# Seam between a mixture of experts and the next attention: the first batch's expert rows gathered and added inside the experts' last groups

## The diff under test

`place` also counts the rows that each expert has from the first batch, and `end_first` says where the blocks that hold those end. GpSimd peels the last two groups out of its loop and mixes their gathers with the 16 gathers of the first batch, each of which waits for `end_first` of its expert; they land in parts of buffers that are free earlier (`landed_in`). VectorE peels its last group and adds three tiles after each of its four blocks, and the last four tiles behind it. In `finish`, `s_over` is waited for only by GpSimd ahead of its gathers of batch 1 and by VectorE behind the first batch's maxima; memory rows, mask and the ffn's down weights are all loaded after the first batch's last add. GpSimd does the first batch's second normalization after 14 gathers in place of 20. The buffer `identr` is shared by both stages, and some buffers of `finish` are allocated in another order.

```diff
+        pfirst, first_blk = ps("pfirst", [P, E]), one_e
...
+            eng.matmul(pfirst[:, :], ones16[:, :], cum16[:, TPB - 1, :], start=True, stop=True).then_inc(s_count, 1)
...
-            eng.tensor_copy(endb[:, :], end[:, :])
+            eng.tensor_copy(endb[:, 0:E], end[:, :])
+            for less in (1, 2):
+                eng.tensor_scalar_add(endb[:, E - 1 + less:E + less], end[:, E - 1:E], -float(less * GB))
...
+            eng.wait_ge(s_count, 2)
+            link(eng.tensor_scalar(first_blk[:, :], pfirst[:, :], -1.0 / P, (P - 1) / 2 / P, ALU.mult, ALU.add))
+            link(eng.tensor_scalar(first_blk[:, :], first_blk[:, :], ROUND, -ROUND, ALU.add, ALU.add))
+            link(eng.tensor_tensor(first_blk[:, :], first_blk[:, :], nblk[:, :], ALU.subtract))
+            link(eng.tensor_tensor(end_first[:, :], end[:, :], first_blk[:, :], ALU.add))
...
-def used_groups(eng, endb):
-
-    end = eng.value_load(endb[0:1, E - 1:E], min_val=T * K // P, max_val=NBLK)
-    return eng.snap((end + GB - 1) // GB, min_val=T * K // P // GB, max_val=NBLK // GB)
-
-
-def each_group(eng, begin, groups, one):
-
-    least, four = T * K // P // GB, 4
+def used_groups(eng, endb, less=0):
+
+    end = eng.value_load(endb[0:1, E - 1 + less:E + less], min_val=T * K // P - less * GB, max_val=NBLK - less * GB)
+    return eng.snap((end + GB - 1) // GB, min_val=T * K // P // GB - less, max_val=NBLK // GB - less)
+
+
+def each_group(eng, begin, groups, one, short=0):
+
+    least, four = T * K // P // GB - short, 4
...
-        raw_rows = [W.raw_gu[:, :, :].rearrange("p c f -> p (c f)")[:, bass.ts(n, D)] for n in range(NWB * DC * 2 * I // D)] + [W.raw_d[:, n, :] for n in range(NWB * 2)]
+        raw_gu = W.raw_gu[:, :, :].rearrange("p c f -> p (c f)")
+        gu_rows = [[raw_gu[:, bass.ts(n * 3 + m, D)] for m in range(3)] for n in range(NWB)]
+        b61, b62, b63 = [n % NWB for n in range(E - NWB, E)]
+
+
+        landed_in = [held[:, 0, :], held[:, 1, :], held[:, 2, :], *gu_rows[b61], W.raw_d[:, b61 * 2, :], W.raw_d[:, b61 * 2 + 1, :],
+                     *gu_rows[b62], *gu_rows[b63], W.raw_d[:, b62 * 2, :], W.raw_d[:, b62 * 2 + 1, :]]
...
-            for u in range(2):
-                eng.wait_ge(s_y[u], groups * 32 + 16)
-            eng.sem_inc(s_over, 1)
...
-            ends = [eng.value_load(endb[0:1, E - K + k:E - K + k + 1], min_val=E - K + k + 1, max_val=NBLK) for k in early]
+            ends = [eng.value_load(end_first[0:1, E - K + k:E - K + k + 1], min_val=E - K + k, max_val=NBLK) for k in early]
...
+            before_last = used_groups(eng, endb, 2)
...
-            eng.wait_ge(W.s_low_gu, E * 2)
-            eng.wait_ge(W.s_low_d, E * 2)
-            for k in early:
+
+            for n in range(2):
+                i = eng.snap(before_last + (n + 1), min_val=least + 1, max_val=NBLK // GB)
+                eng.tensor_copy(idx_last[n][:, :], blk_tok[:, bass.ds(i * GB, GB)]).then_inc(s_last, 1)
+
+            def gather_last(n, u):
+                i = eng.snap(before_last + (n + 1), min_val=least + 1, max_val=NBLK // GB)
+                eng.wait_ge(s_g[u], i * 16)
+                peX.wait(eng, (i - 1) * GB + u, "xT")
+                apart(eng, s_apart)
+                eng.indirect_dma_start(xg[:, u, :].bitcast(F32), None, h_dram, bass.IndirectOffsetOnAxis(ap=idx_last[n][:, u:u + 1], axis=0)).then_inc(s_g[u], 16)
+
+            def gather_early(k):
                 eng.wait_ge(s_y[0], (ends[k] + 1) // 2 * 16 + 16)
                 eng.wait_ge(s_y[1], ends[k] // 2 * 16 + 16)
                 apart(eng, s_apart)
@@ -1308,13 +1332,36 @@
                     n = k * TPB + i
                     if n >= AHEAD:
                         eng.wait_ge(s_early[n % AHEAD], n // AHEAD * 16)
-                    if n >= len(raw_rows):
-                        m = n - len(raw_rows)
-                        dveE.wait(eng, 0, f"k{m // TPB}_{m % TPB}")
                     apart(eng, s_apart)
-                    eng.indirect_dma_start(raw_rows[n % len(raw_rows)], None, y_dram, bass.IndirectOffsetOnAxis(ap=slot8[:, i, k:k + 1], axis=0)).then_inc(s_early[n % AHEAD], 16)
+                    eng.indirect_dma_start(landed_in[n], None, y_dram, bass.IndirectOffsetOnAxis(ap=slot8[:, i, k:k + 1], axis=0)).then_inc(s_early[n % AHEAD], 16)
+
+            def split(experts):
+                eng.wait_ge(W.s_low_gu, experts * 2)
+                apart(eng, s_apart)
+
+            eng.wait_ge(s_last, 2)
+            gather_last(0, 0)
+            gather_last(0, 1)
+            dveD.wait(eng, FC - 1, "words")
+            gather_early(0)
+            gather_last(0, 2)
+            split(E - 2)
+            gather_early(1)
+            gather_last(0, 3)
+            gather_early(2)
+            gather_last(1, 0)
+            eng.wait_ge(W.s_low_d, (E - 2) * 2)
+            gather_early(3)
+            split(E - 1)
+            gather_last(1, 1)
+            gather_early(4)
+            split(E)
+            for k in early[5:]:
+                if k == K - 1:
+                    eng.wait_ge(W.s_low_d, E * 2)
+                gather_early(k)
             for u in range(GB):
-                eng.wait_ge(s_g[u], (groups + 1) * 16)
+                eng.wait_ge(s_g[u], (groups + (u < 2)) * 16)
...
+            def blocks(i, first, beside=None):
                 before = begun(eng, i * GB - 2) if first else eng.snap(kept, min_val=0, max_val=E - NWB)
                 for u in range(GB):
                     before = one(i * GB + u, u, before, first)
+                    if beside is not None:
+                        beside(u)
...
-            each_group(eng, begin, used, group)
-
+            last = used_groups(eng, endb, 1)
+            each_group(eng, begin, last, group, 1)
+
+            dveE.start(eng)
+
+            def add_early(ns):
+                for n in ns:
+                    k, i = divmod(n, TPB)
+                    eng.wait_ge(s_early[n % AHEAD], (n // AHEAD + 1) * 16)
+                    if k > 0:
+                        dveE.wait(eng, 0, f"k{k - 1}_{i}")
+                    dveE.done(eng.scalar_tensor_tensor(X[:, i, :], landed_in[n], w8[:, i, k:k + 1], X[:, i, :], ALU.mult, ALU.add), f"k{k}_{i}")
+
+            ADDS = 3
+            blocks(last, False, lambda u: add_early(range(u * ADDS, u * ADDS + ADDS)))
             dveB.wait(eng, 2 * FC - 1, "bits")
             dveD.wait(eng, FC - 1, "words")
             dveB.done(eng.tensor_tensor(low_bits[:, :], low_bits[:, :], held[:, WORDS, :].bitcast(I32), ALU.bitwise_or), "bits")
-            dveE.start(eng)
-            for k in early:
-                for i in firsts:
-                    n = k * TPB + i
-                    eng.wait_ge(s_early[n % AHEAD], (n // AHEAD + 1) * 16)
-                    if k > 0:
-                        dveE.wait(eng, 0, f"k{k - 1}_{i}")
-                    dveE.done(eng.scalar_tensor_tensor(X[:, i, :], raw_rows[n % len(raw_rows)], w8[:, i, k:k + 1], X[:, i, :], ALU.mult, ALU.add), f"k{k}_{i}")
+            add_early(range(GB * ADDS, K * TPB))
...
+            groups = used_groups(eng, endb)
+            added.wait(eng, 0, f"k{K - 1}_{TPB - 1}")
+            apart(eng, s_apart)
             load_T(0)
             eng.dma_start(open8[:, :, :], a["mask"].unsqueeze(0).to_broadcast([P, B, S])).then_inc(s_m, 16)
-
-            added.wait(eng, 0, f"k{K - 2}_{TPB - 1}")
-            apart(eng, s_apart)
             load(0)
+            for u in range(2):
+                eng.wait_ge(s_y[u], groups * 32 + 16)
+            eng.sem_inc(s_over, 1)
             eng.dma_start(gs[:, :], a["gate_s"]).then_inc(s_s, 16)
             eng.dma_start(us[:, :], a["up_s"]).then_inc(s_s, 16)
             eng.dma_start(ds_[:, :], a["down_s"].unsqueeze(0).to_broadcast([P, D])).then_inc(s_s, 16)
-            added.wait(eng, 0, f"k{K - 1}_{TPB - 1}")
-            apart(eng, s_apart)
             eng.dma_start(Wdn[:, :, :].rearrange("p f d -> p (f d)").bitcast(F32), ffn_d).then_inc(s_ffn, 16)
...
-            gather(1, places[:3])
-            deviations_a(0)
-            gather(1, places[3:])
-            gather(2, places[:4])
+            gather(1, places[:14])
             deviations_4(0)
-            gather(2, places[4:9])
+            gather(1, places[14:])
+            gather(2, places[:9])
             deviations_a(1)
...
-            eng.wait_ge(s_over, 1)
             added.wait(eng, 0, f"k{K - 1}_0")
-            keep_clock(6)
-            eng.wait_ge(s_identr, 1)
+            keep_clock(4)
             turn(0, "x3T", "n")
             scores(0)
             keep_clock(3)
+            turn_probs(0)
+            read(0)
...
-            eng.wait_ge(s_over, 1)
-            eng.tensor_copy(identr[:, :], ident[:, :]).then_inc(s_identr, 1)
-            link(eng.memset(ones[:, :], 1.0))
...
+            maxima(0)
+            eng.wait_ge(s_over, 1)
+            link(eng.memset(ones[:, :], 1.0))
             find_odd()
-            add(1, adds[:2])
-            maxima(0)
```

(88 more changed lines are left out.)

## What the kernel has to compute

```python
x = x + _L0_xattn_ref(_layernorm(x), ctx_2048, ...)
x = x + _L0_ffn_ref(_layernorm(x), gate_weight, w_gate, w_up, w_down)
x = x + _L1_xattn_ref(_layernorm(x), ctx_2048, mask)
x = x + _L1_ffn_ref(_layernorm(x), gate_w, up_w, down_w, gate_s, up_s, down_s)

def _moe_forward(...):               # E, K, I = 64, 8, 192
    scores = softmax(x @ gate_weight.T)
    topk_w, topk_idx = top_k(scores, K); topk_w /= sum(topk_w)
    ...                              # tokens sorted by expert
    g, u = ragged_dot(sorted_tokens, w_gate, sizes), ragged_dot(sorted_tokens, w_up, sizes)
    outs = ragged_dot(silu(g) * u, w_down, sizes)[inv]
    y = sum(outs.reshape(-1, K, h) * topk_w[:, :, None], axis=1)
def _L1_xattn_ref(hidden, memory, mask):
    scores = where(mask, hidden @ memory.T * D ** -0.5, -1e30)
    return softmax(scores) @ memory
def _L1_ffn_ref(...):                # 512 -> 1408 -> 512
    return (silu((x @ gate_w.T) * gate_s) * ((x @ up_w.T) * up_s)) @ down_w.T * down_s
```

## The kernel as it stood

| | us |
|---|---|
| median of 3 runs | 1504.96 (1504.64 to 1510.03) |
| profiled execution, its own time | 1502.87 |
| span of its profile | 1500.8 |
| PE busy | 1393.6 (93%), 8755 instructions |
| DVE busy | 1040.2 (69%) |
| ACT busy | 880.1 (59%) |
| POOL busy | 595.2 (40%) |
| `m_g` and `m_y` (experts), share of the chain that ended last | 14% and 8% |
| `G<-y_rows` gathers on POOL, 112 of them | 116.2 busy, 1.038 each |

### Profiler output for the unedited kernel

The page is one execution under the profiler, slowest core; times in us unless marked ns, Lnnn a source line. Parts: engine busy times, 40 slices in busy tenths (PEclk is TensorE's granted clock), DMA queues, the critical chain, the costliest instruction groups (busy, mean ns, idle before and its releaser), DMA issues.

```text
span 1500.8 us, 39125 instructions
## 1 busy us (share of the span) xinstructions
PE 1393.6 (93%) x8755; PEld 1185.1 (79%) x8756; DVE 1040.2 (69%) x2224; ACT 880.1 (59%) x2150; POOL 595.2 (40%) x697
## 2 busy tenths in 40 slices
PE   7999999989845999999999999999994899999998
PEld 5887766667624888888999998898993788888888
DVE  5555699966697777777777776667656666677732
ACT  5555699964376666666676666666651433444442
POOL 1222588861112322323222333322236766766322
PEclk9999999999955999999999999999997899999999
DMA  6221594001162778888788877787748545544100
GB/s 231 85 85 57 213 364 140 2 5 63 51 259 85 252 263 295 272 277 293 264 274 276 283 264 255 241 286 255 254 148 305 179 152 155 154 152 128 56 18 26
DMA packets 93291, 278.26 MB, mean 185 GB/s; under 512 B 12757, under 2 KB 12886, under 8 KB 92502
## 3 DMA queue, kind: packets, MB, share of 16 engines
q1 hardware_dynamic: 45910, 156.67, 30.2%
q0 software_dynamic: 23680, 77.61, 17.4%
q10 hardware_dynamic: 23616, 43.00, 7.6%
HBM read 209.07 MB, written 76.81 MB: 190 GB/s over the span
## 4 chain that ended last, share of the span: by engine, by line
PE 34%; DMA 10%; issue 10%; POOL 5%; ACT 3%; DVE 3%; ACTq 2%; SPq 1%; DVEq 1%; POOLq 0%
PE m_g L1343 14%; PE m_y L1363 8%; PE f_g L1824 5%; DMA raw_d<-in_exp_d 5%; DMA y_rows<-y 4%; POOL G L1697 2%; PE f_y L1839 2%; PE m_x L1328 2%; POOL hT_low L1703 2%; ACT y L1534 1%; ACTq L1205 1%; DVE X L1879 1%; PE f_sc L1776 1%; ACTq L1538 1%; PE f_x L1762 0%
## 5 line engine op out<-in xcount | busy, mean ns | idle before, releaser
L1271 POOL DMA_INDIRECT xg<-h_rows,idx x168 | 172.1, 1025 | 452.7 <-PE m_x L1328 442.9
L1343 PE MATMUL m_g<-wgu_high,bxTh 128*128 x660 | 236.1, 358 | 6.9 <-DVE bxTl L1414 6.5
L1343 PE MATMUL m_g<-wgu_low,bxTh 128*128 x660 | 223.3, 338 | 0.0
L1343 PE MATMUL m_g<-wgu_high,bxTl 128*128 x660 | 223.2, 338 | 0.0
L1114 DVE TENSOR_TENSOR wgu_low<-raw_gu,wgu_high (+1 forms) x128 | 122.5, 959 | 88.4 <-ACT wgu_high L1102 66.0
L1824 PE MATMUL f_g<-x4T_high,ffn_gu 128*128 128x256 f32 x704 | 174.2, 290 | 4.7 <-DVE x4T_low L1949 4.7
L1824 PE MATMUL f_g<-x4T_low,ffn_gu 128*128 128x256 f32 x704 | 167.7, 281 | 0.0
L1102 ACT ACTIVATE wgu_high<-raw_gu (+1 forms) x128 | 108.0, 846 | 76.3 <-issue 73.3
L1363 PE MATMUL m_y<-wd_high,hidTm 128*128 x328 | 139.6, 426 | 3.9 <-ACT y L1534 1.6
L1824 PEld LDWEIGHTS f_g<-x4T_high,ffn_gu 128*128 128x128 f32 x704 | 133.4, 189 | 10.5 <-issue 9.0
L657 POOL TENSOR_TENSOR prob<-prob,inv 128x512 f32<-128x512 f32 x128 | 130.5, 1041 | 24.9 <-DVE inv L603 23.1
(11 more groups left out here) (277 smaller groups left out, 3293.7 us busy)
## 6 DMA issues: line engine op xcount, KB each, us to landing
raw_gu<-in_exp_gu SPq DMA_DIRECT2D x64, 768.0 KB, 6.7
y_rows<-y ACTq DMA_DIRECT2D x164, 256.0 KB
raw_d<-in_exp_d SPq DMA_DIRECT2D x64, 512.0 KB, 7.5
y_rows<-zero SPq DMA_DIRECT2D x64, 256.0 KB, 3.5
ffn_gu<-ffn_gu_words SPq DMA_DIRECT2D x1, 5632.0 KB, 22.4
raw_c<-in_ctxT SPq DMA_DIRECT2D x16, 256.0 KB, 2.7
X<-in_x SPq DMA_DIRECT2D x4, 1024.0 KB, 5.6
h_rows<-h SPq DMA_DIRECT2D x16, 256.0 KB, 2.0
```

Of the source, the lines that this page charges most:

```text
L1271: eng.indirect_dma_start(xg[:, u, :].bitcast(F32), None, h_dram, bass.IndirectOffsetOnAxis(ap=idx[half][:, u:u + 1], axis=0)).then_inc(s_g ...
L1343: m = eng.matmul(pg[u % 2][:, 0:2 * I], xT[l][:, u % 2, c, :], W.gu[r][:, buf * DC + c, :], start=c == 0 and n == 0, stop=c == DC - 1 and ...
```

## Expected

The prediction took GpSimd's order of work behind the first batch's last add as the limit. It summed 1505.0 - 10.5 gained at the seam + 2.5 lost ahead of it = 1497 us, range 1490 to 1503.

## On the chip

| | before | after |
|---|---|---|
| median us | 1505.46 (20 runs) | 1502.56 (20 runs) |
| span of the profiled execution, us | 1500.8 | 1499.1 |
| start of the experts' last matmul | 1129.7 | 1133.8 |
| end of the first batch's last add | 1146.05 | 1135.27 |
| first ffn matmul | 1176.9 | 1167.8 |

The time lies inside the range given, at its upper end.

A forecast was written before the change was run, and what follows sets the result against it.

The forecast's parts named there:

- 10.5 gained around the seam: Between the experts and the ffn: adds end about 13 us earlier, of which 10 to 11 remain at the eleventh hT_low.
- 2.5 lost ahead of it: Before the seam: slower last expert groups, 1 to 3 us, and counting in the placement, under 1 us; 2.5 in the sum.
- GpSimd's queue as the limit: Behind the last add: GpSimd limits, issuing a G gather every 1.25 us up to the second normalization, then eleven hT_low.
- The end of the adds: First batch's adds: only four, 0.75 us each, stand behind the last block; they end at about 1133, about 13 us earlier.
- from the last add to the eleventh hT_low: This stretch grows from 66.3 us to 68 to 69, since 25 gathers must be issued before batch 1's first normalization.
- the event that cost most: At the start of the ffn: the first ffn matmul comes 14 to 18 us earlier, then waits for batch 1's normalization.
- the first ffn matmul 14 to 18 us earlier: At the start of the ffn on TensorE: its first matmul, at 1177.2 before, may come 14 to 18 us earlier.
- "under 1 us" for the placement: In the placement, ahead of the experts: counting the first batch's rows costs under 1 us.
- 1 to 3 us for the experts: In the last expert groups: 0.75 us adds and peeled code on VectorE and GpSimd cost 1 to 3 us.
- The other side: Last expert groups: leaving loops early stalls VectorE and GpSimd, TensorE waits 6 us or more; ends at 1508; slower 0.09.

## Afterwards

### Why the prediction was wrong in size and right in sign

**The outcome.** The change makes the kernel 2.9 us faster (1505.46 to 1502.56, ratio 0.9976, 0.9964 to 0.9987). The prediction said 8 us, as 10.5 gained around the seam and 2.5 lost ahead of it; against the median measured beside the change that is 8.5. In the profiled pair the loss was 1.0 + 1.9 = 2.9, and the gain from the experts' last matmul to the end 5.8, so it is the gain that came out short.

**The main cause.** The change does bring the first ffn matmul 13.1 us closer to the experts' last matmul (34.1 us behind it for 47.2), but at batch 1's first normalization, ten microseconds later, only 7.0 of these are left, and at the end 5.8. GpSimd works in program order, and that normalization stands behind eleven gathers of batches 1 and 2, which at 1.30 us each on average took from 1163.8 to 1178.1. The moments that it needs were there at 1173.2. ScalarE and VectorE both wait for it before they may go on with batch 0's ffn, and so TensorE stood still for 6.17 us and then ran at a granted clock of 0.58 in the next 8 us, against 1.00. With the same gathers in another order, four of them moved behind that normalization, TensorE's wait fell to 1.06 us, the end came 4.4 us earlier from the experts' last matmul, and the kernel took 1495.5 us, ratio to the kernel before 0.9926 (0.9906 to 0.9946); the unmodified change, profiled and timed again, had 0.9964 (0.9948 to 0.9980). With nine of the gathers left out altogether the end came 7.0 us earlier. Late loads and full DMA queues ahead of batch 0's second normalization can't be what these two runs gave back, since that normalization came no earlier in either (28.9 and 29.2 us behind the experts' last matmul for 28.8). They cost something of their own, as below.

**What bounds the seam.** The prediction took GpSimd's queue as the limit all the way behind the last add. From batch 0's second normalization on that was right, as these two runs show. Ahead of it GpSimd itself stood and waited, 2.46 us for SyncE and 3.95 us for moments, and there the prediction was wrong.

**The end of the adds.** It was put at 1133, 13 us earlier; it came at 1135.3, 10.8 earlier, with the drift ahead of the change and the longer experts inside. Counted from the experts' last matmul it came 14.8 us earlier, 1.5 us behind it for 16.3. The mechanism was right: the sixteen gathers were issued by 1124.5 and only four adds stood behind the last block. But a part of it was worth nothing. With all sixteen adds put behind the last group, the last add ended about 6.4 us later and the end of the kernel moved by 2.0. SyncE issues the first loads and signals the last store; with the adds between the blocks it came out of the experts' code only 5.3 us behind their last matmul, 3.8 us after the last add was done.

**The step that failed: from the last add to the eleventh hT_low.** (hT_low is the low part of an ffn chunk, made by GpSimd.) This stretch took 66.3 us before, and the prediction put 68 to 69 after; it was 75.9, from 1135.27 to the end of that operation at 1211.15. The sum had no term for three things, 8.2 us together, which make up the difference of 7 or 8:
- The gathers were to start right behind the first normalization, which was over at 1138.4. They started at 1140.8, since their signal comes from SyncE, behind its leaving of the loop and three loads: 2.46 us. With loads and wait taken off SyncE the end came 3.5 us earlier.
- GpSimd stood idle for 3.95 us for batch 0's second moments. The prediction had them ready as the fourteenth gather was issued. Two things stood ahead of them: mask and memory rows, formerly loaded ahead of the last adds, now arrive while VectorE (5.5 us) and TensorE (2.0 us) stand waiting, and the tiles of batch 1, whose adds come before these moments on VectorE, land slowly beside 2816 KB of down weights, in a median of 9.8 us. With those weights loaded later it was 3.9 us, the wait 1.35, and the end came 2.8 us earlier.
- From the first to the eleventh hT_low it took 28.6 us for 26.9. The lower clock accounts for most of it: 16 ffn matmuls there took 3.54 us for 1.94. With the normalization moved ahead the stretch took 25.6.

The gains of the separate runs (4.4, 3.5 and 2.8 us, each by one trace) share some of the same waits; what they give together was not tried.

The prediction also saw the event that cost most, that the first ffn matmul comes early and then waits for batch 1's normalization. It priced that wait by GpSimd's operations alone, and left out that TensorE is slow behind it. It also had the first ffn matmul 14 to 18 us earlier; it came 9.1 us earlier, 13.1 from the experts' last matmul.

**The costs ahead of the seam.** The prediction had "under 1 us" for the placement and 1 to 3 us for the experts. The placement grew by 0.97: four more VectorE operations stand in a stretch that VectorE limits. The experts grew by 1.9 in the profiled pair, which fits but doesn't prove the 1 to 3, since seven traces with the change scatter from 1.0 to 6.7 us above the one before. In their last group the blocks took 4.18, 4.27 and 3.91 us for 3.79, 3.81 and 3.85, 0.9 in all, of which the adds are about 0.6. The last matmul then came 1.2 us later behind its predecessors than before, and two blocks in the third group from the end took another 0.8. The rest is scatter of single blocks, in both directions. Which share of these 1.2 and 0.8 us the peeled code has was not tried.

**The other side.** The prediction's way to a slower kernel was that TensorE would wait 6 us or more inside the last groups. It did not happen: its longest wait there was 2.78 us.

### What to carry to other kernels

When work is taken off the seam between two stages, follow each engine that works in program order to the first thing of the next batch that others wait for, and see what stands ahead of it there. An engine that starts early gains little if it soon waits for one whose own work has not become shorter. Moving a normalization of two columns ahead of four gathers gave 4.4 us by the trace, more than the 2.9 us of the whole change; put it where its input arrives. And when the signal of a stage's end is moved to another engine, ask when that engine itself comes out of its loops.

### What the runs showed of the hardware

Leaving a loop with dynamic ends costs an engine microseconds even where nothing is waited for. VectorE showed 3.47 us without an instruction behind the experts in the kernel before, for which the profile names nothing that it waited for, and 3.45 us ahead of its peeled group in the changed one. TensorE showed 2.78 us ahead of the experts' last matmuls, and SyncE issued its first load at 1139.03 in the changed kernel, 3.8 us behind the last add that it waits for and 4.15 behind the last block's result.

For SyncE the chain of the changed kernel shows where this time goes (start, us, what):

```profile
1134.98 0.04 SPq L1237
...
1135.64 0.05 SPq L1158
...
1136.30 0.05 SPq L1158
...
1136.95 0.05 SPq L1158
...
1137.84 0.05 SPq L1155
...
1138.37 0.27 SPq L1143
...
1139.03 0.35 SPq L1703
```

L1158 is the `If(i < groups)` of the inner loop and L1155 that of the outer one. The loops run to fixed ends, and an iteration that isn't needed is stepped through and skipped. The 164 blocks make 41 groups, the last of them the first in its four, so three passes of the inner loop are skipped, 0.66 us apart, then one of the outer loop; then SyncE reads the count of groups again (L1143). So the delay depends on how many iterations are left over. The Trainium skill (Runtime: NRT & Kernel Launch, Instruction fetch mechanics) says that a taken branch out of the prefetched code forces a fetch; no run here shows whether that is part of these 0.66 us.
